# Four layers of attention on eight cores: the last layer's value products behind six folds, no filler products at its scores, mixes ahead of projections

## The edit

Three things change. The `next` tokens are planned with twice the duration, and the two that make the values are planned after the sixth of the eight folds. The two places in the folded layer's scores where filler products stood (tiles 0 and 2) have none. In the second layer, the two mixes of a group come ahead of its two projections.

```diff
-              (WINDOWED, "row", 0, 0, 1): 3, (WEIGHTED, "att", 0): 2, (FOLDED, "scores", 0, 0): 6, (FOLDED, "scores", 2, 0): 6})
+              (WINDOWED, "row", 0, 0, 1): 3, (WEIGHTED, "att", 0): 2})
...
-    outs = lambda g: [t for i in range(FULL * g, FULL * g + FULL) for t in (("mix", i), ("out", i))]
+    outs = lambda g: [(what, i) for what in ("mix", "out") for i in range(FULL * g, FULL * g + FULL)]
...
+FOLDS_LATE = 2
...
-    for n in range(NNEXT):
-        plan.fill((FOLDED, "next", n), 1.0, [("act", 0.35)], at=setup)
+    for n in range(NNEXT // 2):
+        plan.fill((FOLDED, "next", n), 2.0, [("act", 0.35)], at=setup)
     plan.add("pool", (FOLDED, "kbd"), 2.3, one("act", "next", NNEXT // 2 - 1))
-    plan.add("pool", (FOLDED, "vbd"), 2.6, one("act", "next", NNEXT - 1), one("pool", "pads"), one("pool", "kbd"))
     for pp in range(NPAIR // 2):
         for kk in range(ND):
             plan.fill((FOLDED, "fold", kk, pp), 0.5, split(0.4, 0.5), one("pool", "kbd"))
+    for n in range(NNEXT // 2, NNEXT):
+        plan.fill((FOLDED, "next", n), 2.0, [("act", 0.35)], one("pe", "fold", ND - 1, NPAIR // 2 - FOLDS_LATE))
+    plan.add("pool", (FOLDED, "vbd"), 2.6, one("act", "next", NNEXT - 1), one("pool", "pads"), one("pool", "kbd"))
```

## The computation

```python
x = _L0_xattn_ref(x, ctx, ...)     # causal attention with context keys, then an MLP
x = _L1_xattn_ref(x, ctx, ...)     # linear + windowed attention:
    combined = concat([linear_out, window_out], -1); x = residual + combined @ Wout
x = _L2_xattn_ref(x, ctx, ctx, mask, weights, ...)   # weighted scores, ends in a layer norm
x = _L3_xattn_ref(x, ctx, ...):    # 16 heads of 64, 77 keys
    q, k, v = split(rms(x) @ wq), split(ctx @ wk), split(ctx @ wv)
    return x + (softmax(q @ k.T) @ v) @ wo
```

## Baseline

| what | value |
|---|---|
| profiled execution, its own time | 375.29 us |
| its span, slowest core (core 0) | 373.6 us |
| spans of the eight cores | 369.2 to 373.6 us |
| mean granted TensorE clock, core 0 and core 5 (the fastest) | 0.988 and 1.000 |
| TensorE busy | 343.4 us (92%) |
| chain that ended last | TensorE 73%, VectorE 12%, ScalarE 7% |
| core 0, 262 to 300 us: TensorE, VectorE busy; clock | 34.95, 20.24 us; 1.00 |
| core 0, 300 to 330 us: TensorE, VectorE busy; clock | 26.93, 18.28 us; 0.94 |
| core 0, 330 to 346 us: TensorE, VectorE busy; clock | 16.00, 13.72 us; 1.00 |
| core 0, 346 us to the end: TensorE, VectorE busy; clock | 22.90, 13.57 us; 0.96 |

### One profiled run, no edit

One profiled execution on the slowest core, in us unless ns is written; L12 is line 12 of the kernel. 1 busy time (PEld: TensorE's weight loads), 2 busy tenths in 40 slices (PEclk: granted clock), 3 DMA queues, 4 the chain that ended last, 5 costly groups with the idle time before them and its releaser, 6 DMA issues.

```text
span 373.6 us, 7606 instructions; the slowest of 8 cores (369.2 to 373.6 us)
## 1 busy us (share of the span) xinstructions
PE 343.4 (92%) x2861; PEld 235.3 (63%) x2861; DVE 243.3 (65%) x557; ACT 201.1 (54%) x349; POOL 126.2 (34%) x197
## 2 busy tenths in 40 slices
PE   5998899998999999899999978999889999989995
PEld 1556444444444444459887765777657878878994
DVE  5467888877898996118566755673228693497841
ACT  1372066568776667984344469647326444345460
POOL 4465001204452444111303555539403200233560
PEclk9999899999999999999999999999999998999999
DMA  7449999670000000000008999444840000000000
GB/s 227 133 64 123 127 129 114 204 264 0 2 3 0 2 2 1 2 2 4 1 2 89 105 112 111 143 160 168 273 178 2 0 2 1 3 0 2 0 30 28
DMA packets 16345, 26.24 MB, mean 70 GB/s; under 512 B 2538, under 2 KB 11690, under 8 KB 15538
## 3 DMA queue, kind: packets, MB, share of 16 engines
q1 hardware_dynamic: 16246, 25.76, 35.7%
q10 hardware_dynamic: 64, 0.01, 0.0%
HBM read 16.49 MB, written 0.53 MB: 46 GB/s over the span
## 4 chain that ended last, share of the span: by engine, by line
PE 73%; DVE 12%; ACT 7%; issue 4%; DMA 2%; POOL 2%; POOLq 0%; DVEq 0%; ACTq 0%
PE banks L824 11%; PE banks L800 9%; PE banks L763 7%; PE banks L266 7%; PE banks L737 4%; PE banks L303 4%; PE banks L1234 4%; DVE nmx_causal L1067 3%; PE banks L754 3%; PE banks L761 3%; PE banks L1900 2%; PE banks L2203 2%; PE banks L849 2%; DMA qs_window<-parts_window 2%; PE banks L835 2%
## 5 line engine op out<-in xcount | busy, mean ns | idle before, releaser
L1067 DVE TENSOR_REDUCE nmx_causal<-banks 128x1 f32<-128x512 f32 (+5 forms) x136 | 80.5, 633 | 13.2 <-PE banks L763 12.9
L951 ACT ACTIVATE probs_causal<-banks 128x640 f32<-128x640 f32 (+3 forms) x84 | 64.6, 798 | 22.1 <-PE banks L800 21.8
L763 PE MATMUL banks<-ks_causal,qs_causal 96*128 96x512 bf16 (+6 forms) x176 | 50.4, 336 | 1.5 <-DVE nmx_causal L1067 0.6
L800 PE MATMUL banks<-qs_causal,ks_causal 97*128 97x256 bf16 (+4 forms) x256 | 41.2, 270 | 1.2 <-ACT probs_causal L951 1.0
L824 PE MATMUL banks<-probs_causal,v_causal 128*17 128x256 f32 (+4 forms) x512 | 39.0, 377 | 1.4 <-ACT oT_causal L962 1.2
L671 POOL TENSOR_SCALAR_AFFINE_SELECT probs_causal<-probs_causal 128x512 f32<-128x512 f32 (+3 forms) x24 | 13.2, 549 | 71.6 <-ACT probs_causal L951 71.5
L800 PEld LDWEIGHTS banks<-qs_causal,ks_causal 97*128 97x128 bf16 (+1 forms) x256 | 21.9, 100 | 14.4 <-ACT probs_causal L951 5.8
L763 PEld LDWEIGHTS banks<-ks_causal,qs_causal 96*128 96x128 bf16 (+1 forms) x176 | 15.7, 100 | 19.4 <-DVE nmx_causal L1067 10.7
L671 POOL TENSOR_SCALAR_AFFINE_SELECT probs_window<-probs_window 128x512 f32<-128x512 f32 (+1 forms) x40 | 21.5, 547 | 18.4 <-ACT probs_window L951 16.7
L893 ACT ACTIVATE qs_causal<-banks 1x512 bf16<-1x512 f32 (+1 forms) x20 | 10.4, 542 | 26.5 <-PE banks L775 26.2
L1067 DVE TENSOR_REDUCE nmx_window<-banks 128x2 f32<-128x384 f32 x32 | 17.4, 557 | 9.9 <-PE banks L763 9.2
(11 more groups left out here) (259 smaller groups left out, 746.1 us busy)
## 6 DMA issues: line engine op xcount, KB each, us to landing
ks_causal<-parts_causal SPq DMA_DIRECT2D x24, 137.6 KB
fs_weighted<-in_fside SPq DMA_DIRECT2D x4, 616.0 KB, 3.7
raw_ff<-in_L_xattn_w SPq DMA_DIRECT2D x2, 1024.0 KB, 8.4
qs_causal<-parts_causal SPq DMA_DIRECT2D x24, 72.0 KB
qs_window<-parts_window SPq DMA_DIRECT2D x24, 64.0 KB, 4.9
ks_window<-parts_window SPq DMA_DIRECT2D x12, 99.2 KB
xk_causal<-in_x_keys SPq DMA_DIRECT2D x2, 512.0 KB, 4.7
wk_folded<-in_L_xattn_wk SPq DMA_DIRECT2D x1, 1024.0 KB, 7.0
```

Of the source, the lines that this page charges most:

```text
L763: ins = pe.matmul(bk[base:base + rows, c:c + m], qs[q][0:KR, h, query:query + rows], ks[q][0:KR, h, key:key + m], start=cover is None, sto ...
L800: ins = pe.matmul(banks[0:nk, at + side, o:o + n], ks[q][0:kr, 2 * pair + side, key:key + nk], qs[q][0:kr, 2 * pair + side, q0:q0 + n], st ...
L951: ins = act.activation(dst, src, ACT.Exp, scale=DH ** -0.5)
L1067: dve.tensor_reduce(dst, src, AX.X, ALU.max, negate=True).then_inc(ring.done["v"], 1)
```

## Forecast, written ahead of the run

From about 262 us on, TensorE was taken to pace the kernel. Mixes 1.4, fillers 0.75 and 1.2, and order 0.4 summed to 3.7 us, with 0.4 taken off for VectorE: predicted 372.0 us, range 369.2 to 375.3.

## Timing with the edit

Change in run time: +2.0%.

The changed kernel takes 382.87 us (median of four runs, 381.12 to 383.94), the kernel before 376.29 us beside it: a ratio of 1.0203, with a 95% interval of 1.0178 to 1.0228. It is 2% slower, 6.6 us, where 372.0 us (369.2 to 375.3) had been forecast.

The account below looks back on a forecast made before the run.

Parts of the forecast that it names:

- The order leaves TensorE's work as it is, 0.4 us of gain: Tail: moving two 1.9 us blocks behind six folds keeps TensorE's work, partly fills a 1.61 us wait; 0.4 us gain.
- The forecast's way to the slower side: Reordered tail waits on later values' operand; without fillers slowest core's clock falls longer; about 377.5 us; slower by over 1%: 0.09.
- had some 3 us in hand: Values' operand in the tail: the new order delays it, but it had some 3 us in hand.
- Fillers, 0.75 + 1.2 = 1.95 us: Folded scores: dropping six products at each of two places gains about 0.75 us at the first, 1.2 us at the second.
- The first term: First filler place: the fold the scores need is ready at 321.78, so fillers cost only about 0.75 us beyond the wait.
- Mixes, 1.4 us: Second group's projections: each waits 0.78 us for ScalarE's copy, twice; mixes ahead cover these waits, 1.4 us expected.

## Afterwards

### Why the prediction was wrong

The main cause of the loss is the new planning of the key and value products, through the order that it gives the whole tail: banks stay full until VectorE comes to them, TensorE waits, and its clock falls. With that planning alone the kernel took 384.39 us; with mixes and fillers changed but the planning left alone it took 372.11 us, against 382.87 us for the whole change. That 372.11 lies so near the forecast of 372.0 is partly luck: the mixes gave 0.5 us and not 1.4, the fillers 2.6 us and not 1.95.

- **"The order leaves TensorE's work as it is, 0.4 us of gain": this step failed: the planning cost 10.8 us.** It counted the work and not the waits that an order makes. With doubled durations and the late dependency together, the planner issues the first fold ahead of the turnings of the weighted layer's last two tiles (20 transposes follow it; 10 do in the kernel before, and with either half of the planning alone). A fold fills one of the three ring banks, and that bank is free only when VectorE has taken the fold's remainder. VectorE's step stood behind four others, the last of them a shift: the fold was rounded by ScalarE at 301.13 us and the bank freed at 304.48, and TensorE stood 2.32 us for it, then 0.99 and 1.05 us for two later folds. The Trainium skill, "TensorE: Matmul & The Clock Gate", section "Architectural detail: the array is 16× 32×32, not 1× 128×128", says that VectorE's queue is strictly first in, first out. The trace agrees: the step, whose data was there at 301.13, starts at 303.95, as the shift ahead of it ends. Neither half of the planning does this by itself: the durations alone left the time at 374.82 us, and the dependency alone cost 5.0 us in another way, below.
- **That VectorE's late steps carry most of the loss was shown** by moving four of them ahead in the changed kernel: 376.39 us, 6.5 of the planning's 10.8 us, with TensorE's order untouched. The larger part came back through the clock: on the core that had been slowest, 1.1 us less idle time ahead of the first folded scores and 5.9 us less for the same products. The other 4.3 us stay with TensorE's order. On full-clock cores the first folded scores still come 4.1 us later than with the old planning (59.60 us after a common start against 55.51), and 3.1 us of that is TensorE standing idle (6.45 against 3.31 us), with waits of 1.32 us for another VectorE step and 1.28 us for a ScalarE copy. What would remove these waits was not tried.
- **The clock doubled the price, but not for want of fillers.** The forecast's way to the slower side named the late values' operand and a clock that falls without fillers, 377.5 us. The clock did fall: on all eight cores between 300 and 320 us, to 0.51 on the slowest from 312 to 320, where 20 products took 4.32 us and not 2.31. But it fell with fillers in place as well (384.39 us for the new planning alone), it stayed at 1.00 on all cores without fillers and with the old planning, and on seven of eight cores with VectorE's steps moved ahead. The fold waits are not the only way to a lower clock: two of the eight cores of the kernel before show 0.91 from 300 to 320 us, with no wait there over 0.61 us. In the run of the planning alone, the core that kept its clock took 5.6 us more than the kernel before from the common start to the end, and the others up to 5.4 us on top.
- **The late values' operand "had some 3 us in hand": too much was read into that.** The operand did stand ready 3.1 us before its first use (322.80 against 325.88 us). With the value products planned after the sixth fold, at the old duration and with nothing else changed, the kernel took 380.13 us, 5.0 us over the kernel before it: the last scores came 3.2 us earlier, but jobs of the operand stood behind them and the first output product came 9.7 us later, behind waits of 1.12 and 1.77 us for the operand. In the whole change this way costs little more: from first scores to the end its core with the least loss of clock needs 108.64 - 62.22 = 46.4 us, the kernel with all but the planning 101.17 - 55.51 = 45.7 us.
- **Fillers, 0.75 + 1.2 = 1.95 us: right in kind, too small.** With the mixes alone the kernel took 374.86 us (375.32 beside it), with mixes and no fillers 372.11 (375.17 beside it), so the fillers are worth 2.6 us; the trace has 103.76 - 101.17 = 2.6 us, 1.2 us at the first place and 1.4 at the second. The first term was mis-sized by a misread row: the fold that is ready at 321.78 us is the sixth, and the first scores need only the first four. Without fillers they start 0.36 us before VectorE's step on the sixth ends, so the fillers covered no wait there.
- **Mixes, 1.4 us: the gain is there, and most of it is paid elsewhere.** Behind the common start near 262 us it is 1.44 us (105.20 - 103.76). But the edit holds for both groups. In the first group the second mix moved in among the window's scores, away from the projection that had stood between, and TensorE now waits 1.18 us for ScalarE there, on every core of the kernels with this edit and on none without it; the kernel with this edit alone took 374.86 us where the one before took 375.32. Only the second group's rows had been read.

### What to carry to other kernels

When a planner or a dependency is altered, compare the order on each engine before adding up durations: a job that is issued early holds its bank until the engine that empties it gets there in its own order, and the jobs behind it wait for that bank. Count an edit in every place where it acts, the second group's gain and the first group's loss alike. Waits close together can cost twice, once as idle time and once as a lower clock behind them: with the new planning alone, 5.6 us and up to 5.4 us more.

### What the runs showed of the hardware

The clock fell though TensorE had not waited longer than 2.32 us at a time. On the slowest core of the change the waits from 300 to 312 us were 0.55, 2.32, 0.99 and 1.05 us, and 0.51 was granted over the next 8 us; with four of VectorE's steps moved ahead, waits of 1.32, 1.28, 0.39 and 0.59 us left the same core at 1.00 in both stretches. The waits alone do not decide it: in the kernel before, the slowest core shows 0.86 from 300 to 312 us, where its longest wait is 0.60 us, and six other cores show 1.00 there. And one program lost very different amounts: with the planning alone, the stretch from 262 us to the end took 110.8 us on one core and up to 116.2 us on another, for the same instructions in the same order.
